# One kernel, one boundary moved: the next pair's turns between sampling and convolution

## The chip, the core and the metric

The program runs on one core of a Trainium2 chip. The metric is device time in microseconds for one execution, from start to end. Before the change the median of three runs is 12063.14 us (12062.09 to 12063.63).

## What is computed

Four residual layers stand one behind another on an input of 2 images, 192 channels, 96 x 96 pixels; each adds to x a function of its group-normalised self. The change touches the first layer alone. It is a pair of deformable 3 x 3 convolutions ("w" and "h") on 180 channels in 10 groups of 18:

```python
xr = conv1x1(x, w_reduce, b_reduce)
offs = conv1x1(xr, w_offset, b_offset)          # 2 x 180 channels of offsets
off_w, off_h = offs[:, :cm], offs[:, cm:]
f_w = deform_conv2d(xr, off_w, w_dcnw, b_dcnw)
f_h = deform_conv2d(xr, off_h, w_dcnh, b_dcnh)
f_avg = (f_w + f_h).mean(axis=(2, 3), keepdims=True)
attn = softmax(conv1x1(f_avg, w_attn, b_attn), axis=1)
f_dcm = attn[:, 0:1] * f_h + attn[:, 1:2] * f_w
return conv1x1(f_dcm, w_expand, b_expand)
```

`deform_conv2d` takes, for each pixel, group and tap, a sample of xr at a place that the offsets give (bilinear, between four neighbours), and multiplies the 180 x 9 samples of a pixel by the weights.

## The kernel before, in words

The stage of the change is `sample_and_convolve`. It works through 2 images x 72 tiles of 128 pixels. In a tile there are 2 convolutions x 10 groups = 20 blocks, numbered n; the loop body takes them in pairs (n, n + 1), 10 pairs to a tile, 1440 pairs in all. The body is written out for 12 tiles (`NBB` = 240 blocks), and each engine has its own copy of the loop, in an order written by hand; semaphores tie them together.

For a block the horizontal weights of the bilinear sample are made by ScalarE (`distance`, L831, and `hats`, L836, one of each per pair) out of offsets that SyncE loads, 864 KB a pair, into a ring of 8 slots (`HX`). TensorE samples (`sample`, L884): for each of 9 taps and each half of the array, one matmul with 64 columns of weights out of `HX` and 5 or 6 rows of xr. 18 matmuls make a block; the profile has two records for each. VectorE multiplies the result by the vertical weights (`weigh`, L1019); GpSimd (`halve`, L955) and VectorE (`quarter`, L1034; `sum_rows`, L1045) add the rows up. That gives `VA`: pixels on the partitions, 162 samples per block.

For the convolution the samples must lie on the partitions. TensorE turns `VA` in pieces of 128 columns (transposes against an identity, L912) into one PSUM bank, `PR`; VectorE copies them to `VT` (`unload`, L1005, L1008), which has two buffers; TensorE multiplies them by the weights (L925) and sums five pairs in `PF`. A group of five pairs has 13 pieces, 2, 3, 2, 3, 3. At the third pair of five (g = 2) two more turns (`turn_sum`, L893) take a finished sum of the tile before, and VectorE copies it out (`keep_sum`, L996).

TensorE's order in the body of pair n, with the waits in brackets, is:

1. the turns of pair n [L909: the sums of pair n are made; GpSimd says so as it passes L951],
2. the sampling of blocks n + 6 and n + 7 [each: L918, the PSUM buffer is free; L879, its hats are made],
3. the convolution of pair n [L920: VectorE has copied the turns of pair n; at g = 0 also L922: the sum before has been taken out of `PF`].

The first matmul of the convolution raises `s_free`. On it SyncE waits (L791) before each pair load (L794). SyncE's queue is in order: behind the tenth pair load of a tile stand the loads for a following tile (`row_loads`: L772 twice, L773; then L778), which VectorE needs for `rows` (L979, waiting at L977), and out of which ScalarE makes the vertical weights (`row_weights`, L847 and L850).

Of the kernel before, what the change touches and what calls it, by code (L numbers as in the profile page):

```python
# [15 lines left out]
NG, TAPS, CG = 10, 9, 18  # L16
# [681 lines left out]
def sample_and_convolve(nc, k):  # L698
# [9 lines left out]
    NB = 2 * NG  # L708
    NRB = 12
    NBB = NB * NRB  # L710
# [3 lines left out]
    LEN = TAPS * CG  # L714
    NPR = NG // 2
    pieces = [range(2 * LEN * g // 128, 2 * LEN * (g + 1) // 128) for g in range(NPR - 1)]
    pieces.append(range(2 * LEN * (NPR - 1) // 128, NCK))
    with Phase(nc, "dc") as p:
# [10 lines left out]
        VA = p.sb([128, 2, NG * LEN])  # L729
# [5 lines left out]
        PR = p.ps([128, 512])  # L735
# [10 lines left out]
        def depth(n):  # L746
            return ROWSOF[n // NB % 3]

        def loops(e, body):
            nw = e.value_load(k.FLAG[0:1, 0:1], min_val=1, max_val=NWIN)  # L750
            for b in range(B):
                for y2 in range(NT // NRB):
                    with e.Fori(0, nw) as w:
                        body(b, y2, w)

        with p.block() as blk:
# [115 lines left out]
            @blk.tensor  # L872
            def _(e):

                def sample(m):
                    i, j, g = m // NB % NRB, m % NB, m % NG
                    if j == 0 and i % 3 == 0:
                        e.wait_ge(s_xw[i // 3 % 2], 16).then_inc(s_xw[i // 3 % 2], -16)
                    e.wait_ge(s_hx, 1).then_inc(s_hx, -1)  # L879
                    nr = depth(m)  # L880
                    for t in range(TAPS):
                        for h in range(2):
                            o, first = 64 * h, BASES[i % 3][h] + t // 3
                            ins = e.matmul(PT[j % 2][o:o + 64, t // 3, t % 3 * nr * CG:(t % 3 + 1) * nr * CG],  # L884
                                           HX[:, m // 2 % RP, m % 2, t * 128 + o:t * 128 + o + 64],
                                           XW[:, i // 3 % 2, first:first + nr, g * CG:(g + 1) * CG],
                                           start=True, stop=True, tile_position=(0, o))
                    ins.then_inc(s_t, 1)

                def turn_sum(i, conv):  # L890

                    for h in range(2):
                        ins = e.transpose(PR[0:HM, (2 + h) * 128:(3 + h) * 128], ACC[:, i % 3, conv, h * HM:(h + 1) * HM],  # L893
                                          k.ident[:, :])
                    return ins

                for m in range(2):
                    sample(m)
                for m in range(2, LEAD):
                    e.wait_ge(s_pt, 1).then_inc(s_pt, -1)  # L900
                    if m % 2:
                        e.sem_inc(s_free, 1)
                    sample(m)
                e.wait_ge(s_w, 16).then_inc(s_w, -16)

                def body(b, y2, w):
                    for n in range(0, NBB, 2):
                        conv, g = n // NG % 2, n % NG // 2
                        e.wait_ge(s_va, 2).then_inc(s_va, -2)  # L909
                        for u, c in enumerate(pieces[g]):  # L910
                            o = min(128, NG * LEN - 128 * c)
                            ins = e.transpose(PR[0:o, u * 128:(u + 1) * 128],  # L912
                                              VA[:, n // NG % 2, 128 * c:128 * c + o], k.ident[:, :])
                        if g == 2:
                            ins = turn_sum((n - 14) // NB % NRB, conv ^ 1)
                        ins.then_inc(s_tr, 1)
                        for m in (n + LEAD, n + LEAD + 1):
                            e.wait_ge(s_pt, 1).then_inc(s_pt, -1)  # L918
                            sample(m % NBB)
                        e.wait_ge(s_vt, 1).then_inc(s_vt, -1)  # L920
                        if g == 0:
                            e.wait_ge(s_ff, 1).then_inc(s_ff, -1)  # L922
                        for u, c in enumerate(pieces[g]):
                            o = min(128, NG * LEN - 128 * c)
                            ins = e.matmul(PF[:, conv * CM:(conv + 1) * CM], VT[0:o, n // 2 % 2, u, :],  # L925
                                           WD[0:o, c, conv, :], start=(c == 0), stop=(c == NCK - 1),
                                           skip_group_check=True)
                            if u == 0:
                                ins.then_inc(s_free, 1)
                        if g == NPR - 1:  # L930
                            ins.then_inc(s_f, 1)

                loops(e, body)
                e.wait_ge(s_ff, 1).then_inc(s_ff, -1)
                turn_sum(NRB - 1, 1).then_inc(s_tr, 1)
                e.wait_ge(s_hx, AHEAD - LEAD).then_inc(s_hx, LEAD - AHEAD)
                e.wait_ge(s_va, 2).then_inc(s_va, -2)
                e.wait_ge(s_pt, 1).then_inc(s_pt, -1)

            @blk.gpsimd  # L940
# [27 lines left out]
            def _(e):  # L968
# [24 lines left out]
                def keep_sum(i, conv):  # L993
                    if conv == 0:
                        e.wait_ge(s_st[i], 16).then_inc(s_st[i], -16)
                    e.tensor_copy(FT[:, i, 2 * conv:2 * conv + 2, :].rearrange("p h x -> p (h x)"), PR[0:HM, 256:512])\  # L996
                        .then_inc(s_out, 1)
# [72 lines left out]
                weigh(5)  # L1070
                sum_rows(2)
                loops(e, body)
                e.wait_ge(s_tr, 1).then_inc(s_tr, -1)
                keep_sum(1, 1)
                e.wait_ge(s_half, 1).then_inc(s_half, -1)
                e.wait_ge(s_sum, 1).then_inc(s_sum, -1)
# [1639 lines left out]
```

## Time and profile before

| | before |
|---|---|
| median of the runs | 12063.14 us |
| the profiled execution's own time | 12053.83 us |
| its span, first to last instruction | 12051.9 us |
| mean granted clock of TensorE | 0.955 |
| TensorE, matmuls (PE) | 11074.3 us busy, 92% |
| TensorE, weight loads (PEld) | 8457.9 us busy, 70% |
| VectorE (DVE) | 9815.6 us busy, 81% |
| ScalarE (ACT) | 10353.3 us busy, 86% |
| GpSimd (POOL) | 5059.6 us busy, 42% |

The profile is of one execution, so its own time stands beside the median. PE are the matmuls and PEld the weight loads of the same engine; a weight load usually runs beside the matmul before it. The end of a matmul is modelled and lies later than the start of the next, so what one matmul costs in a row of them is the distance of the starts, and a record that is longer than the others of its group hides something. "[0.19 <-issue]" behind a row is idle time of that engine ahead of the instruction, and what ended it; "issue" is nothing that the profile shows. A name such as PEq or DVEq with a line is the engine's own queue: a wait that stands there.

### The profile page before, as it was taken

The page shows a single profiled execution, that of the slowest core. Times are in us where ns is not written, and L with a number is a line of the kernel's source. Part 1 is how long each engine was busy: PE and PEld are TensorE (multiplying, and loading weights), DVE is VectorE, ACT ScalarE, POOL GpSimd, SP SyncE. Part 2 cuts the span into 40 slices and gives each one's busy share as a digit, 9 for nine tenths or more (in the row PEclk, how much of TensorE's full clock was granted, in tenths as well). Part 3 has the DMA queues.
Part 4 walks back from the last instruction along what each step waited for, and adds up shares of the span by engine and source line. Part 5 has one row for each costly group of instructions (what it writes and reads, how often), then busy time and mean ns, then how long its engine had stood idle before and what let it go on. Part 6 is the DMA issues. An engine that isn't in the chain of part 4 may idle for free. (4 is left out here: it accounts for less than half of the span.)

```text
span 12051.9 us, 337397 instructions
## 1 busy us (share of the span) xinstructions
PE 11074.3 (92%) x133078; PEld 8457.9 (70%) x133078; DVE 9815.6 (81%) x14111; ACT 10353.3 (86%) x10426; POOL 5059.6 (42%) x3633
## 2 busy tenths in 40 slices
PE   6689999999999999999999999850899899999999
PEld 4389999999999999999999984420633455555555
DVE  4578888888888888888888886799878788888888
ACT  3299999999999999999999993596778899998998
POOL 0033333333333433343333430133200588888887
PEclk9899999999999999999999995985999899999999
DMA  6488888888888888888888888444544333333332
GB/s 165 129 223 213 214 218 217 218 214 211 215 214 214 217 216 219 218 219 216 215 216 215 219 205 198 136 163 132 171 150 156 116 101 102 108 101 103 101 101 85
DMA packets 818421, 2128.02 MB, mean 177 GB/s; under 512 B 145699, under 2 KB 414369, under 8 KB 674497
## 3 DMA queue, kind: packets, MB, share of 16 engines
q1 hardware_dynamic: 800912, 2072.13, 64.3%
q10 hardware_dynamic: 15120, 30.71, 0.7%
q8 instruction: 1080, 17.69, 0.7%
q14 instruction: 477, 3.90, 0.1%
q0 software_dynamic: 832, 3.59, 0.1%
HBM read 1782.85 MB, written 323.30 MB: 175 GB/s over the span
## 5 line engine op out<-in xcount | busy, mean ns | idle before, releaser
L884 PE MATMUL dc_p<-dc_t 96*64 96x90 f32 (+1 forms) x103896 | 4658.9, 247 | 144.9 <-issue 71.7
L884 PEld LDWEIGHTS dc_p<-dc_t 96*64 96x64 f32 x103896 | 4370.8, 136 | 418.1 <-issue 416.4
L955 POOL TENSOR_TENSOR dc_t<-dc_t 128x324 f32<-128x324 f32 (+1 forms) x2885 | 2591.8, 898 | 4028.3 <-DVEq L1043 2738.2
L1019 DVE TENSOR_TENSOR dc_t<-dc_p,dc_t 128x810 f32<-128x810 f32 (+1 forms) x2886 | 3043.5, 1055 | 896.4 <-DVEq L1016 861.1
L831 ACT ACTIVATE dc_t<-dc_t 96x2304 f32<-96x2304 f32 x1447 | 3189.0, 2204 | 105.6 <-ACTq L830 104.5
L836 ACT ACTIVATE dc_t<-dc_t 96x2304 f32<-96x2304 f32 x1446 | 3049.9, 2109 | 0.0
L2545 DVE TENSOR_TENSOR_SCAN ms_t<-ms_t,ms_p 128x512 f32<-128x512 f32 x1728 | 2127.0, 1270 | 283.7 <-PE ms_p L2487 203.7
L2461 POOL TENSOR_TENSOR ms_t<-ms_t 128x1536 f32<-128x1536 f32 x576 | 1987.9, 3456 | 503.3 <-DVE ms_t L2545 499.6
L2497 PE MATMUL ms_p<-ms_t,top_t 128*128 128x512 f32 x3456 | 1774.7, 596 | 0.0
L925 PE MATMUL dc_p<-dc_t 128*128 128x180 f32 (+1 forms) x7488 | 1536.5, 337 | 3.4 <-issue 2.0
L2487 PEld LDWEIGHTS ms_p<-top_t,ms_t 128*128 128x128 f32 x6912 | 850.9, 141 | 966.4 <-issue 693.8
L925 PEld LDWEIGHTS dc_p<-dc_t 128*128 128x128 f32 (+1 forms) x7488 | 1137.7, 190 | 177.7 <-issue 9.2
L2433 ACT ACTIVATE ms_t<-ms_t 128x384 f32<-128x384 f32 x2304 | 1222.2, 602 | 24.2 <-PE ms_p L2487 24.1
L2440 ACT ACTIVATE ms_t<-ms_t 128x512 f32<-128x512 f32 x1728 | 1114.1, 708 | 0.0
L2487 PE MATMUL ms_p<-top_t,ms_t 128*128 128x128 f32 x6912 | 1049.3, 275 | 56.4 <-DVE ms_t L2545 50.5
L1045 DVE TENSOR_TENSOR dc_t<-dc_t 128x324 f32<-128x324 f32 x1442 | 730.8, 507 | 0.0
L1005 DVE COPY dc_t<-dc_p 128x256 f32<-128x256 f32 (+1 forms) x1440 | 673.8, 468 | 11.7 <-DVEq L1000 7.5
L912 PE MATMUL dc_p<-top_t,dc_t 128*128 128x128 f32 (+1 forms) x3744 | 646.9, 273 | 0.6 <-issue 0.3
L979 DVE TENSOR_TENSOR dc_t<-dc_t 128x225 f32<-128x225 f32 (+1 forms) x580 | 410.2, 708 | 250.6 <-DVEq L977 250.4
L2497 PEld LDWEIGHTS ms_p<-ms_t,top_t 128*128 128x128 f32 x3456 | 522.2, 191 | 15.7 <-DVE ms_t L2555 11.4
L912 PEld LDWEIGHTS dc_p<-top_t,dc_t 128*128 128x128 f32 (+1 forms) x3744 | 496.2, 140 | 18.9 <-issue 1.4
L1034 DVE TENSOR_TENSOR dc_t<-dc_t 128x324 f32<-128x324 f32 x962 | 465.2, 484 | 0.4 <-issue 0.2
(258 smaller groups left out, 9527.7 us busy)
## 6 DMA issues: line engine op xcount, KB each, us to landing
dc_t<-sxd SPq DMA_DIRECT2D x1447, 864.0 KB, 6.1
ms_t<-bcd SPq DMA_DIRECT2D x576, 256.0 KB, 3.3
dc_t<-xrT SPq DMA_DIRECT2D x49, 675.0 KB, 9.7
kvd<-wk_t SPq DMA_DIRECT2D x18, 1536.0 KB, 5.1
szd<-mi_t SPq DMA_DIRECT2D x36, 768.0 KB, 4.4
xvd<-mi_t SPq DMA_DIRECT2D x36, 768.0 KB, 4.8
dld<-mi_t SPq DMA_DIRECT2D x36, 768.0 KB, 3.4
ms_t<-dld SPq DMA_DIRECT2D x36, 768.0 KB, 6.8
```

Source lines behind the costliest of these rows:

```text
L831: e.activation(HX[:, q % RP, :, :], HX[:, q % RP, :, :], ACT.Abs, bias=QX[:, 0:1]).then_inc(s_ab, 1)
L836: e.activation(HX[:, q % RP, :, :], HX[:, q % RP, :, :], ACT.Relu, bias=1.0, scale=-1.0)\
L884: ins = e.matmul(PT[j % 2][o:o + 64, t // 3, t % 3 * nr * CG:(t % 3 + 1) * nr * CG], HX[:, m // 2 % RP, m % 2, t * 128 + o:t * 128 + o + 6 ...
L912: ins = e.transpose(PR[0:o, u * 128:(u + 1) * 128], VA[:, n // NG % 2, 128 * c:128 * c + o], k.ident[:, :])
L925: ins = e.matmul(PF[:, conv * CM:(conv + 1) * CM], VT[0:o, n // 2 % 2, u, :], WD[0:o, c, conv, :], start=(c == 0), stop=(c == NCK - 1), sk ...
L955: e.tensor_tensor(ZH[:, n % 4, :, 0:m], z[:, :, 0:m], z[:, :, nr * CG - m:nr * CG], ALU.add)\
L1019: e.tensor_tensor(Zt[:, n % 4, 0:nr * LEN].rearrange("p (b m i) -> p b m i", b=3, i=CG), PT[n % 2][:, :, 0:3 * nr * CG].rearrange("p b (m ...
L2433: ins = e.activation(BU[:, i % RT, tb, :], UT[:, c % 2, tb, 0:DI], ACT.Copy, scale=UT[:, c % 2, tb, DI + n:DI + n + 1])
L2461: e.tensor_tensor(G[:, i % RG, :, :], HH[:, i % RH, :, :], CB[:, i % RB, :].unsqueeze(1).to_broadcast([128, ND, T]), ALU.mult).then_inc(s_ ...
L2487: ins = e.transpose(PB[:, d, tb * 128:(tb + 1) * 128], BU[:, i % RT, tb, d * 128:(d + 1) * 128], k.ident[:, :])
L2497: e.matmul(PY[:, d, :], k.ident[:, :], G[:, i % RG, d, :], start=(n == 0), stop=(n == NS - 1))\
L2545: e.tensor_tensor_scan(HH[:, i % RH, d, :], DA[:, i % RA, d, :], PB[:, d, :], CAR[:, n, d:d + 1], ALU.mult, ALU.add).then_inc(s_scan, 1)
```

## The change

The turns become a function of the pair, `turn(n)`. Ahead of the loop stands `turn(0)`. In the body of pair n, `turn(n + 2)` stands behind the two samplings and the wait for VectorE's copy, and ahead of the convolution of pair n. So the order is: sampling (n + 6, n + 7), turns (n + 2), convolution (n). The last pair's body turns what is in `VA` for the first pair of the next pass; behind the loop one wait for it is gone on TensorE, and VectorE takes two signals there in place of one. Nothing else is changed on the other engines.

```diff
+                def turn(n):
+                    conv, g = n // NG % 2, n % NG // 2
+                    e.wait_ge(s_va, 2).then_inc(s_va, -2)
+                    for u, c in enumerate(pieces[g]):
+                        o = min(128, NG * LEN - 128 * c)
+                        ins = e.transpose(PR[0:o, u * 128:(u + 1) * 128],
+                                          VA[:, conv, 128 * c:128 * c + o], k.ident[:, :])
+                    if g == 2:
+                        ins = turn_sum((n - 14) // NB % NRB, conv ^ 1)
+                    ins.then_inc(s_tr, 1)
+
+                turn(0)
+
                 def body(b, y2, w):
                     for n in range(0, NBB, 2):
                         conv, g = n // NG % 2, n % NG // 2
-                        e.wait_ge(s_va, 2).then_inc(s_va, -2)
-                        for u, c in enumerate(pieces[g]):
-                            o = min(128, NG * LEN - 128 * c)
-                            ins = e.transpose(PR[0:o, u * 128:(u + 1) * 128],
-                                              VA[:, n // NG % 2, 128 * c:128 * c + o], k.ident[:, :])
-                        if g == 2:
-                            ins = turn_sum((n - 14) // NB % NRB, conv ^ 1)
-                        ins.then_inc(s_tr, 1)
                         for m in (n + LEAD, n + LEAD + 1):
                             e.wait_ge(s_pt, 1).then_inc(s_pt, -1)
                             sample(m % NBB)
                         e.wait_ge(s_vt, 1).then_inc(s_vt, -1)
+                        turn((n + 2) % NBB)
                         if g == 0:
                             e.wait_ge(s_ff, 1).then_inc(s_ff, -1)
                         for u, c in enumerate(pieces[g]):
...
                 turn_sum(NRB - 1, 1).then_inc(s_tr, 1)
                 e.wait_ge(s_hx, AHEAD - LEAD).then_inc(s_hx, LEAD - AHEAD)
-                e.wait_ge(s_va, 2).then_inc(s_va, -2)
                 e.wait_ge(s_pt, 1).then_inc(s_pt, -1)
...
                 loops(e, body)
-                e.wait_ge(s_tr, 1).then_inc(s_tr, -1)
+                e.wait_ge(s_tr, 2).then_inc(s_tr, -2)
                 keep_sum(1, 1)
```

## Rows read from the trace of the kernel before

**Rows 1.** One line's instructions (ns min/median/max, first and last start); a stretch's busy time.

```profile
L884 PE MATMUL dc_p<-dc_t x103896: 237/240/415, 631.9 to 7217.5; 96*64 96x90 f32 x132, 96*64 96x108 f32 x68
...
core 0: us, PE busy (x) PEld busy (x) DVE busy (x) ACT busy (x) POOL busy (x), PEclk, DMA share, GB/s
1200.00:7000.00 5800.00, 5703.18 (x102013) 5292.82 (x102009) 4784.28 (x8011) 5532.36 (x3052) 2282.08 (x2543) 1.00 0.85 216
```

**Rows 2.** Timeline, an undisturbed pair: start us, us, engine, line, count [idle before].

```profile
4006.75 1.18 PE L925 MATMUL dc_p<-dc_t 128*128 128x180 f32 x6
...
4007.76 0.49 PE L912 MATMUL dc_p<-top_t,dc_t 128*128 128x128 f32 x3
...
4008.18 2.83 PEld L884 LDWEIGHTS dc_p<-dc_t 96*64 96x64 f32 x72 [0.19 <-issue]
4008.19 3.01 PE L884 MATMUL dc_p<-dc_t 96*64 96x90 f32 x72
...
4009.96 1.00 DVE L1019 TENSOR_TENSOR dc_t<-dc_p,dc_t 128x810 f32<-128x810 f32 x1 [0.48 <-DVEq L1016]
...
4011.13 1.18 PE L925 MATMUL dc_p<-dc_t 128*128 128x180 f32 x6
```

**Rows 3.** Convolution matmuls: a pair's first alone, all of 1200:7000, their group (mean ns).

```profile
L925 PE MATMUL dc_p<-dc_t x1: 420/420/420, 4011.1 to 4011.1; 128*128 128x180 f32 x1
...
L925 PE MATMUL dc_p<-dc_t x6614: 313/316/669, 1202.6 to 6998.6; 128*128 128x180 f32 x180, 84*128 84x180 f32 x15
...
L925 PE MATMUL dc_p<-dc_t 128*128 128x180 f32 x6614 | 1356.6, 337 | 3.4 <-issue 2.0 <-PEq L922 0.8 <-PEq L920 0.3
```

**Rows 4.** Turns in a later stage: timeline, one first turn, all turns of a line.

```profile
10349.83 0.49 PE L2477 MATMUL ms_p<-top_t,ms_t 128*128 128x128 f32 x3
...
10350.42 0.55 PE L2477 MATMUL ms_p<-top_t,ms_t 128*128 128x128 f32 x3
...
L2477 PE MATMUL ms_p<-top_t,ms_t x1: 327/327/327, 10350.4 to 10350.4; 128*128 128x128 f32 x1
...
L2487 PE MATMUL ms_p<-top_t,ms_t x6912: 272/273/476, 9429.4 to 12026.5; 128*128 128x128 f32 x198
...
10000.60 0.60 PE L2487 MATMUL ms_p<-top_t,ms_t 128*128 128x128 f32 x4
10001.04 1.02 PE L2497 MATMUL ms_p<-ms_t,top_t 128*128 128x512 f32 x2
```

**Rows 5.** Timeline, a pair with row work: GpSimd passing L951, and the convolution.

```profile
2304.78 0.77 POOL L955 TENSOR_TENSOR dc_t<-dc_t 128x324 f32<-128x324 f32 x1 [0.61 <-POOLq L951]
...
2305.87 1.18 PE L925 MATMUL dc_p<-dc_t 128*128 128x180 f32 x6
```

**Rows 6.** Timeline at a tile's start: convolution, pair load, row loads, and who waits.

```profile
2288.54 1.18 PE L925 MATMUL dc_p<-dc_t 128*128 128x180 f32 x6
...
2289.21 0.30 SPq L794 DMA_DIRECT2D dc_t<-sxd  x1
...
2289.56 1.64 SPq L772 DMA_DIRECT2D dc_t<-oyd  x2
...
2297.06 0.39 DVE L979 TENSOR_TENSOR dc_t<-dc_t 128x225 f32<-128x225 f32 x1 [2.13 <-DVEq L977]
...
2298.78 0.45 PE L884 MATMUL dc_p<-dc_t 96*64 96x90 f32 x6 [0.27 <-PEq L879]
```

**Rows 7.** Waits, 1200 to 7000 us: us in total, times, longest.

```profile
PE dc_p L884 <- issue: 62.9, 74, 2.5
PE dc_p L884 <- PEq L879: 28.4, 44, 2.8
...
DVE dc_t L979 <- DVEq L977: 211.1, 127, 4.6
...
ACT dc_t L831 <- ACTq L830: 87.7, 112, 3.9
```

**Rows 8.** Timeline of ScalarE, two pairs without row weights between.

```profile
4030.06 2.20 ACT L831 ACTIVATE dc_t<-dc_t 96x2304 f32<-96x2304 f32 x1
...
4034.18 2.20 ACT L831 ACTIVATE dc_t<-dc_t 96x2304 f32<-96x2304 f32 x1
```

## Prediction

> **What bounds the kernel now.** I first asked where the changed code runs. The matmuls of the sampling run from 631.9 to 7217.5 us [rows 1], so this stage is 6586 us, 55% of the span; the chain that ended last lies wholly in a later stage and says nothing of it. The stage is 1440 turns of one loop (2 images x 72 tiles x 10 pairs), 4.57 us each. A "pair" is one pass of TensorE: turns of pair n, two samplings for pair n+6, convolution of pair n.
>
> Second, the busy time in the middle of the stage [rows 1]: TensorE 5703 of 5800 us (98%), ScalarE 95%, VectorE 82%, at a granted clock of 1.00 (the 2.4 GHz level). A busy matmul engine can still be waiting inside its records, so third I read one undisturbed pair [rows 2]. Its groups follow each other without a gap: convolution at 4006.75, turns at 4007.76, sampling at 4008.19, next convolution at 4011.13: 4.38 us. VectorE, which needs the sampling's result, waits for TensorE (0.48 us idle before L1019). So in such a pair TensorE's own instructions set the time, and a nanosecond taken from them is taken from the pair.
>
> Fourth, what those instructions lose. Sampling loads weights of 64 columns into half the array, turns and convolution weights of 128 columns into all of it. At each change of that size the load of the first weights can't go beside the matmul before it. It shows twice per pair: 0.19 us without a weight load before the sampling [rows 2], and a first matmul of the convolution that is recorded with 420 ns where the median of its group is 316 [rows 3]. That is 104 ns a pair. The group's mean of 337 ns says the same: 21 ns x 6614 records = 139 us, over 6614/5.2 = 1272 pairs 0.109 us (each matmul has two records; a convolution has 2 or 3 blocks, 2.6 on average).
>
> **The change, part by part.** No instruction is added in the loop. The 13 turns of a group of five pairs (and the two turns of the finished sum, L893) move from behind the convolution to ahead of it, one pair's worth earlier; before the loop stands turn(0), and behind it one turn more (0.4 us, once).
>
> (1) *Sampling to turns, in place of sampling to convolution.* The change of size is the same, but the weights loaded in the open are now those of a turn. This boundary isn't in the trace undisturbed. The nearest row is in a later stage: there turns of the same shape (128x128 f32) follow a 16-row block, another change of size. Three turns take 0.49 us when they follow a full-size matmul and 0.55 us behind the small block; the first of the latter is recorded with 327 ns where the median of such turns is 273 [rows 4]. So a turn's load in the open costs 54 ns. Bounds: 54 (that row) to 104 (the convolution's); I take 54, as it is the same instruction.
>
> The Trainium skill, in TensorE: Matmul & The Clock Gate, section LDWEIGHTS (loading the stationary operand), says that the time of a weight load goes by its columns, P/1.2 ns, whatever else is loaded. Turns and convolution have 128 columns both, 107 ns each, and by that rule this exchange would be worth nothing. The convolution's 104 ns agree; the turn's 54 ns do not, and I go by them.
>
> (2) *Turns to convolution, in place of convolution to turns.* The convolution's first load must fit under the last turn. The nearest row: four turns start at 10000.60 and the full-size matmul behind them at 10001.04, 0.44 us or 0.11 us a turn [rows 4], as between turns. Hidden, so 0; in the open it would be 104 ns more.
>
> (3) *Convolution to sampling, in place of turns to sampling.* Again a change of size, the same sampling weights: the 0.19 us before them stay. Taken as 0; 0.02 us either way, the spread of that gap, is within the range.
>
> Sum on TensorE: 104 - 54 = 50 ns a pair x 1440 = **72 us** (79 with 0.109).
>
> (4) *The waits that move.* The wait for the turn's input (L909) comes earlier by a convolution, right behind the wait for VectorE's copy (L920), and the sampling is queued behind both. Its input is there when GpSimd passes L951. A tight case, a pair with row work on VectorE: GpSimd goes on at 2304.78, the new place of the turn is where the convolution stood, 2305.87 [rows 5]. That is 1.1 us of margin. Cost 0. The convolution's own input, the copy of the last turns, is a whole pair old; VectorE gets the next turns earlier than it has time for them.
>
> (5) *What the later convolution releases.* Its first matmul gives SyncE the leave for the next pair load, and behind that load, in order, stand the row loads of the next tile. With two turns ahead, that matmul ends 54 + 2 x 109 - 104 = 0.17 us later. These loads are late already: convolution at 2288.54, pair load at 2289.21, row load at 2289.56, and VectorE waits 2.13 us for them at 2297.06; TensorE then waits 0.27 us [rows 6]. Over 5800 us VectorE waits there 211.1 us, once in each of 127 tiles, but TensorE only 28.4 us, in 44 of them [rows 7]: the rest is slack. The wait grows by 0.17, plus 0.05 for the pair between that gets shorter, plus 0.05 less slack: 0.27 us. At 50 tiles (44 of 127, scaled to 144) that is 14 us; tiles just below the threshold join, so I take 64: **17 us**. Bounds 0 and 144 x 0.27 = 39.
>
> (6) *The other waits of TensorE*, 62.9 us in 74 pieces whose releaser the profile doesn't show [rows 7]. A faster engine meets them earlier, by up to three pairs' gain, 0.15 us: 0 to 84 x 0.15 = 13 us, I take **6**.
>
> Net: -72 + 17 + 6 = -49 us. The profiled execution took 12053.8 us (span 12051.9), so 12005 there; the median of the runs is 9.3 us above that execution, and 12063.1 - 49 = **12014 us**. With the bounds: -79 to -72 + 39 + 13 = -20, so 11984 to 12043.
>
> **The rivals.** *Columns alone.* A turn's load in the open costs what the convolution's does, 104 ns; TensorE gains nothing, the row loads are still later: 12063 + 17 = 12080. For it: both have 128 columns. Against: 327 over 273 ns [rows 4]. Chance 0.07.
>
> *Another engine takes over.* ScalarE is 95% busy. It starts a pair's first function at 4030.06 and the next at 4034.18: 4.12 us [rows 8], and the row weights come on top. If it can't go faster the gain is swallowed: about 12050. For it: 95%. Against: 87.7 us of its idle time are waits for pair loads (L830) [rows 7], which TensorE's pace releases, and in ordinary pairs TensorE doesn't wait for it. Chance 0.10.
>
> *Slower: the convolution's first load isn't hidden behind a turn.* The place is the boundary of (2). Then both first loads are in the open, 54 + 104 against 104 now: +54 ns x 1440 = +78, with the row loads +95: 12158. It decides from a step of more than 109 + 50 ns between the last turn and the first convolution matmul. Against it is the 0.11 us of [rows 4]; for it, that the full-size matmul there has 512 columns, not 180. Chance 0.06.
>
> *The turn comes before its input.* TensorE would stand at L909 with the samplings behind it. It needs the 1.1 us of (4) to be used up. In tiles with late rows that is thinkable: a wait of 0.5 us in one pair of ten would be +72 us and undo the gain; 12063 to 12090. Chance 0.03, on the slow side.
>
> **How the numbers follow.** The forecast, 12014, has 0.74; its own range is 11984 to 12043, nearly all of it faster by more than 0.2%. That is 24 us, about what a measurement of this kernel can tell from no change. Faster is below 12039, so 0.74. Same: takeover 0.10 and most of the columns rival, 0.05; 0.15. Slower: 0.06 + 0.03 + 0.02 = 0.11. For the range I take the forecast's and the takeover's case, 11985 to 12060; about 0.82.
>
> **What would show it.** The first convolution matmul at the group's 316 ns, its mean falling from 337 to 316, and the first turn of a pair at 327 instead of 273, in a pair of 4.33 where it is 4.38 now. Step (5): VectorE's wait at L977 up from 211 us to about 240, TensorE's idle time at L884 up by some 15 to 25. Wrong: a first turn above 375 ns, a first convolution matmul above 370, waits at L909, or unchanged pairs with ScalarE at 98%.

## The result, and the profile after

The changed kernel takes 12043.84 us (median of 22 runs, 12010.07 to 12074.45); the kernel before takes 12066.32 us beside it (22 runs, 12047.50 to 12081.10). The ratio is 0.9983, 95% interval 0.9976 to 0.9989: 20 us faster (13 to 29), where 49 were forecast. The sign held, but more than half of the forecast gain is missing. The time lies in the stated range, 11985 to 12060 us, but just outside the forecast's own bounds, 11984 to 12043. The range was drawn up to 12060 for the case that ScalarE takes over, and that did not happen: that the time lies in it is luck. The profiled execution took 12010.07 us, the fastest of all; two more under the profiler took 12021.30 and 12027.90 us, and a second one of the kernel before 12045.17 us.

TensorE's own instructions did nearly what was forecast. In the changed kernel the convolution is L931, the turns are L911, the sampling is still L884. Its timeline over two undisturbed pairs, the columns as in [rows 2]:

```profile
3980.35 0.55 PE L911 MATMUL dc_p<-top_t,dc_t 128*128 128x128 f32 x3
3980.73 1.08 PE L931 MATMUL dc_p<-dc_t 128*128 128x180 f32 x6
3981.74 3.01 PE L884 MATMUL dc_p<-dc_t 96*64 96x90 f32 x72
3984.69 0.44 PE L911 MATMUL dc_p<-top_t,dc_t 128*128 128x128 f32 x2
3984.96 1.08 PE L931 MATMUL dc_p<-dc_t 128*128 128x180 f32 x6
3985.97 3.01 PE L884 MATMUL dc_p<-dc_t 96*64 96x90 f32 x72
```

Six convolution records take 1.08 us where [rows 2] have 1.18, and three turns 0.55 us: the 0.06 us that [rows 4] showed for turns behind a change of size. From sampling to sampling, with two turns and three convolution blocks between, it is 4.23 us here. The same composition in the kernel before began at 4008.19 [rows 2] and ended, in the same view, with

```profile
4012.46 0.45 PE L884 MATMUL dc_p<-dc_t 96*64 96x90 f32 x6
```

which is 4.27 us. By groups, convolution and turns of the changed kernel from 1200 to 7000 us (count | busy us, mean ns | idle before):

```profile
L931 PE MATMUL dc_p<-dc_t 128*128 128x180 f32 x6648 | 1232.9, 317 | 1.5 <-issue 0.8 <-PEq L928 0.4
L911 PE MATMUL dc_p<-top_t,dc_t 128*128 128x128 f32 x3323 | 645.1, 295 | 4.1 <-issue 2.3 <-PEq L908 1.7
```

The mean of a convolution matmul fell from 337 ns [rows 3] to 317, that of a turn rose from 273 to 295: 22 ns x 3323 records over 1278 pairs, 57 ns for the first of a pair. From the start of a pair's first convolution matmul to the next it is 155 ns, where the others take 152; it was 257. Taking each of the 30 positions in a cycle of three tiles at its undisturbed length, the pairs of a cycle fell from 133.17 to 131.81 us, 45 ns a pair, 65 us in the stage.

The waits took part of that back. Waits of the same stretch, TensorE, then VectorE, then ScalarE (us in total, times, longest), to read against [rows 7]:

```profile
PE dc_p L884 <- issue: 65.5, 75, 2.2
PE dc_p L884 <- PEq L879: 53.3, 76, 1.8
...
PE dc_p L911 <- PEq L908: 1.7, 3, 0.9
...
DVE dc_t L984 <- DVEq L982: 247.7, 128, 4.7
...
ACT dc_t L831 <- ACTq L830: 71.1, 104, 2.1
```

VectorE waits 248 us for the row loads where it waited 211, and TensorE stands ahead of a sampling 76 times where it was 44, 53 us for 28. The turns' new wait for their input (L908) is there three times in 1278 pairs.

How VectorE's wait becomes TensorE's shows in the tile of [rows 6]. Behind the row work that began at 2297.06, VectorE's next multiplication is

```profile
2297.37 0.99 DVE L1019 TENSOR_TENSOR dc_t<-dc_p,dc_t 128x810 f32<-128x810 f32 x1
```

It ends at 2298.36; GpSimd then signals that the PSUM buffer is free (L948, at 2298.47 in the trace), and the sampling starts at 2298.78. The wait carries the name L879, the wait for ScalarE's hats, only because that one stands last ahead of a sampling. In all 44 such waits of the kernel before and all 76 of the changed one the signal that came last is GpSimd's, and 42 and 68 of them end within 2.5 us of a row instruction for which VectorE had waited.

The time of the stage itself (first to last record) and the waits in it, added up from the distances of matmul starts that exceed by over 40 ns those of the same two in an undisturbed pair (waits and clock without the stage's first 30 us or so):

| traces of | stage us | ahead of a sampling | inside a sampling | clock at 1.2 GHz, us |
|---|---|---|---|---|
| kernel before, two | 6588, 6588 | 36, 42 | 91, 83 | 58, 51 |
| changed kernel, three | 6559, 6553, 6561 | 69, 60, 64 | 89, 91, 95 | 38, 61, 44 |

In the stage, then, the traces show 31 us of gain: 65 from shorter pairs, 25 lost ahead of samplings, the rest in small pieces, some 5 us of it inside samplings. The second and third execution of the changed kernel are longer than the first by time outside the stage, which takes 5450, 5467 and 5465 us there (kernel before: 5464 and 5455).

### The profile page after: what moved, and what is told of

It reads as the page before. It is cut to its first block and busy times, and to the rows that moved or that the text cites. A ratio compares the mean times of both kernels' runs of the same rounds, so it can differ in the third digit from the quotient of the medians.

```text
span 12008.1 us, 337401 instructions
## 1 busy us (share of the span) xinstructions
PE 10988.1 (92%) x133080; PEld 8349.2 (70%) x133080; DVE 9783.4 (81%) x14111; ACT 10352.8 (86%) x10426; POOL 5088.2 (42%) x3633
## 5 line engine op out<-in xcount | busy, mean ns | idle before, releaser
L884 PE MATMUL dc_p<-dc_t 96*64 96x90 f32 (+1 forms) x103896 | 4651.8, 247 | 178.6 <-PEq L879 97.5
L884 PEld LDWEIGHTS dc_p<-dc_t 96*64 96x64 f32 x103896 | 4364.3, 136 | 499.5 <-issue 498.3
L960 POOL TENSOR_TENSOR dc_t<-dc_t 128x324 f32<-128x324 f32 (+1 forms) x2885 | 2620.3, 908 | 3968.7 <-DVEq L1048 2681.4
L931 PE MATMUL dc_p<-dc_t 128*128 128x180 f32 (+1 forms) x7488 | 1389.5, 317 | 2.1 <-issue 1.5
L931 PEld LDWEIGHTS dc_p<-dc_t 128*128 128x128 f32 (+1 forms) x7488 | 1144.0, 191 | 5.0 <-issue 4.5
L911 PE MATMUL dc_p<-top_t,dc_t 128*128 128x128 f32 (+1 forms) x3746 | 727.6, 295 | 4.2 <-issue 2.3
L911 PEld LDWEIGHTS dc_p<-top_t,dc_t 128*128 128x128 f32 (+1 forms) x3746 | 379.6, 139 | 177.0 <-issue 8.5
```

Of the source, the lines that this page charges most:

```text
L960: e.tensor_tensor(ZH[:, n % 4, :, 0:m], z[:, :, 0:m], z[:, :, nr * CG - m:nr * CG], ALU.add)\
```

## The experiments

Two theories stood at first. **Row loads**: TensorE's gain is real, and the later leave for SyncE's loads gives part of it back. **Elastic waits**: whatever TensorE saves beyond some 20 us, other waits take, wherever the leave is raised.

**The leave on the first turn.** The changed kernel, `s_free` raised 0.09 us earlier than in the kernel before:

```diff
+                        if u == 0 and release:
+                            ins.then_inc(s_free, 1)      # on the first turn
...
-                            if u == 0:
-                                ins.then_inc(s_free, 1)  # on the first convolution matmul
```

> The changed kernel, but the leave for SyncE's next pair load (s_free) is raised by the first turn of the pair and no longer by the first matmul of the convolution. That record ends 0.33 us behind the start of the turns, where the kernel before raised it 0.42 us behind the start of the convolution, so the loads leave 0.09 us earlier than before the change. Theory (row loads): TensorE's own work is some 46 ns a pair shorter, 66 us, and what the change gives back is the later leave for the row loads; with the leave back in its place the whole comes through: 60 to 75 us faster than the kernel before (ratio 0.994 to 0.995), VectorE's wait for the row loads at 200 to 230 us between 1200 and 7000 us, against 248 in the changed kernel. Rival (elastic waits): whatever TensorE saves beyond some 20 us is taken by its other waits, wherever the leave is raised: ratio 0.998, as the changed kernel.

Measured: 12037.20 us against 12076.04, ratio 0.9965 (0.9955 to 0.9975), 42 us faster. That is twice the gain of the change and still short of the 60 us that the first theory wanted. VectorE's wait was back at 214 us, but of TensorE's 65 us 23 were missing. So the later leave costs, and it isn't all. The trace cannot show where the 23 went: it is of the slowest of the eleven runs (12070.85 us), and in it the waits with no releaser alone are 98 us where the traces of the changed kernel have 66 to 72.

**The later leave alone.** The kernel before, with `if u == 1` in place of `if u == 0` ahead of the raise:

> The kernel before with the leave raised by the third of the convolution's matmul records instead of the first, 0.3 us later; nothing else is changed, no matmul is longer or shorter. It is the price of a late leave by itself. Theory (row loads): VectorE's wait at L977 grows from 211 to about 250 us, TensorE's waits by some 40 us: ratio 1.002 to 1.004. Rival (elastic waits): 1.000, since the leave isn't what the change lost its gain by.

Measured: 12095.14 us, ratio 1.0016 (1.0007 to 1.0024), 19 us slower with not one matmul changed. The waits of the stretch answer to it:

```profile
PE dc_p L884 <- PEq L879: 45.8, 72, 1.8
...
DVE dc_t L979 <- DVEq L977: 247.6, 127, 3.6
```

VectorE's wait is that of the changed kernel (248 us), by 0.3 us of lateness alone, and 72 waits ahead of a sampling stand where there were 44. The rival of elastic waits said 1.000 and falls for this part. The theory's 40 us were twice too many. The price is 19 us for 0.30 us, so about 11 us for the 0.17 us of the change.

**The early leave**, in both kernels: the raise goes to the first sampling matmul of the pair, some 3 us earlier, once for each order of the turns.

```diff
+                            if release and t == 0 and h == 0:
+                                ins.then_inc(s_free, 1)
                     ins.then_inc(s_t, 1)
...
-                            sample(m % NBB)
+                            sample(m % NBB, release=m == n + LEAD)
```

> The changed kernel with the leave for the next pair load raised by the first sampling matmul of the pair, some 3 us ahead of the convolution. The slot of the ring was sampled a pair before. Theory (row loads): VectorE's wait for the row loads, 1.7 us a tile before the change, goes to nearly nothing, and with it TensorE's waits that follow from it (28 us between 1200 and 7000 us before the change, 53 behind it): 66 + 32 = about 98 us faster than the kernel before, ratio 0.991 to 0.993. Rival (elastic waits): ratio 0.998, the row wait gone and TensorE's idle time moved to other places.

> The kernel before with the same early leave (first sampling matmul), its turns where they were. Theory (row loads): only the waits that follow from late row loads go, about 32 us (28.4 us scaled from 5800 us to the stage): ratio 0.997 to 0.998; and the difference to the changed kernel with early leave is TensorE's own 66 us. Rival (elastic waits): 1.000.

Measured: with the change 11899.04 us, ratio 0.9858 (0.9842 to 0.9874); without it 11926.25 us, 0.9874 (0.9860 to 0.9889). Both theories missed. Without the change the early leave is worth 152 us, nearly five times the 32 that the first theory gave it, and the two orders lay only 27 us apart, where it wanted 66. Further executions of the three kernels give the spread:

> The changed kernel as it is, a second execution under the profiler. The first one took 12010 us, the fastest of 22, where their median is 12044; so what a usual execution loses isn't in that trace. Theory (row loads): TensorE's waits ahead of a sampling (L884 on L918 and L879) are larger here, above 69 us in the stage, and those inside a sampling stay near 89. Rival (code): the waits inside a sampling, where no semaphore stands and each ends 1.2 to 1.7 us behind a packet of the instruction queue, grow to 110 to 130 us, and the granted clock falls more often with them. Second rival (elsewhere): the sampling stage takes 6559 us as before and the time is lost in other stages.

> The same kernel a third time, for the spread: by each theory the part that grows with the time of the execution is the cause of it.

> The kernel before, a second execution under the profiler, for the spread of its waits: the first took 12054 us, its runs 12047 to 12099. Theory (row loads): waits ahead of a sampling near 36 us in the stage, those inside it near 91. Rival (code): waits inside the sampling are less spread than in the changed kernel.

> The changed kernel with the early leave, a second execution under the profiler; the first took 11870 us, the fastest of 4 (to 11917). Row loads aren't late in it. Theory (row loads): nothing is left to give the gain back, so the stage is within 10 us of the 6410 us of the first. Rival (code): it is 20 to 40 us longer, by waits inside the sampling. Second rival (elsewhere): the difference lies outside the stage.

Those of the changed kernel and of the one before stand in the table above. For the changed kernel the first theory missed: the waits ahead of a sampling are not above the 69 us of the first trace. So did its rival, code: those inside a sampling are 91 and 95 us, not 110 to 130. The second rival, other stages, held: what makes these executions longer than the first lies there. From trace to trace of one kernel the stage varies by 8 us, the waits inside a sampling by 8, and it is the waits ahead of a sampling that part the changed kernel (60 to 69) from the one before (36, 42). The changed kernel with the early leave took 11893.67 us, its stage 6428 us where the first trace had 6410; its waits inside a sampling were 47 us for 37 and its time at the low clock 34 us for 7. The row loads are in time in both, so they can't be the cause of those 18 us, which lie between the 10 of the first theory and the 20 to 40 of its rival.

**The row loads alone.** To part them from the pair loads, only they go forward, past five pair loads in SyncE's order (the expectation says six), for eleven tiles of twelve, in both kernels; the leave stands as it was in each.

```diff
-                        row_loads(i, b, ti, y)
+                        if i == 0:
+                            row_loads(i, b, ti, y)
...
+                            if q == 4 and i + 1 < NRB:
+                                row_loads(i + 1, b, e.snap(t0 + w + (y + 1) * NWIN), y + 1)
```

> The changed kernel with the leave where the change has it; only the row loads of the next tile are issued six pairs earlier in SyncE's order (not for the first of 12 tiles). It parts the lateness of the row loads from that of the pair loads. Theory (row loads): the waits ahead of a sampling, 60 to 69 us in three traces of the changed kernel, go but for a twelfth; against the kernel before, TensorE's own 66 us and the 39 us of such waits there come through, less some 10 us of other waits: about 95 us faster, ratio 0.991 to 0.993, and 50 to 60 us faster than the kernel before with the same edit. Rival (elastic waits): the difference to the kernel before with the same edit stays at 20 to 30 us, as between the two kernels with the early leave (11899 and 11926 us).

> The kernel before with the same earlier row loads. Theory (row loads): the 36 to 42 us of waits ahead of a sampling go, nothing else: ratio 0.996 to 0.998. If instead the early leave brought its 1.3% by the pair loads and the code that shares their queues, this one stays at 0.997 and the early leave is more than row loads.

> The changed kernel with the early leave, timed again beside the next one, since four runs of each gave 27 us between them where TensorE's own instructions differ by 66. Theory (row loads): 50 to 60 us faster than the kernel before with the early leave. Rival (elastic waits): 20 to 30 us.

> The kernel before with the early leave, timed again beside the last one: 11926 us within 5 us by either theory, as four runs of it gave 11921 to 11927.

Measured: with the change 11891.31 us (11880 to 11902), ratio 0.9863 (0.9847 to 0.9880); without it 11941.57 us (11938 to 11959), 0.9906 (0.9889 to 0.9922). They are 50 us apart, and no run of one reaches the other. With the row loads out of the way the change brings 50 of its 65 us; with them as they were, 20. The early leave, timed again, gave 11888.81 and 11928.37 us, 40 us apart: between the 50 to 60 of the first theory and the 20 to 30 of the other. The two sizes expected of the early row loads, 95 and some 39 us, were too small; they brought 165 and 113.

The waits of the kernel before with early row loads, TensorE's and VectorE's:

```profile
PE dc_p L887 <- issue: 27.5, 41, 2.5
PE dc_p L928 <- PEq L923: 0.8, 1, 0.8
...
DVE dc_t L982 <- DVEq L980: 8.9, 9, 1.7
```

and of the changed kernel with them:

```profile
PE dc_p L887 <- issue: 27.2, 40, 2.5
PE dc_p L914 <- PEq L911: 2.9, 5, 0.8
...
DVE dc_t L987 <- DVEq L985: 10.2, 10, 1.8
```

Nothing is left ahead of a sampling but a few us, in either order. And the waits with no releaser went from 62.9 us [rows 7] to 27.5, though no semaphore stands there. By starts, those inside a sampling are 40 and 42 us in these two traces where they were 83 to 95, and the clock was at 1.2 GHz for 7 and 10 us. Moving three small loads was thus worth 113 us in the kernel before (0.94% of its 12057), where the waits that I had counted for them were 39: those 39, some 47 us inside the samplings, and about 24 by the clock (last section).

## Why the prediction was wrong

**What bounds the kernel**: held. In undisturbed pairs TensorE's own instructions set the time, and the pair became shorter by what they lost.

**(1) Sampling to turns**: held but for its size. A turn's first load in the open costs 57 ns where 54 were taken from another stage, and the convolution's 104 ns are gone, but for 3 ns on the way to its second matmul. It is 45 ns a pair, 65 us for 72. The 337 to 316 of the convolution that I asked for came as 337 to 317.

The rival *columns alone* is out, as a turn's load in the open costs 57 ns here and not 104. By the rule of the Trainium skill, TensorE: Matmul & The Clock Gate, section LDWEIGHTS (loading the stationary operand), the loads of turns and convolution, both of 128 columns, take the same time; the traces of both stages show 54 to 57 ns against 104 for f32 data, and the measurement decides.

**(2), (3), (4)**: held. Nothing is in the open between turn and convolution (a mean of 317 leaves room for none), the gap ahead of the sampling stayed at 0.20 us, and L908 waits in three pairs.

**(5) What the later convolution releases**: the right mechanism, and the step that failed, by its size. I took 17 us, 0.27 us in 64 tiles; between the two kernels it cost 25 us of waits ahead of samplings in the traces, and 30 us by the runs: 50 us of gain with early row loads, 20 without. The 0.27 us was about right: VectorE's wait rose from 1.66 us a tile to 1.94 (in the other two traces to 1.85 and 1.87). What I had too small is the number of tiles in which that reaches TensorE. The part of the 0.17 us of lateness, 11 us, agrees with the run with the later leave (19 x 0.17 / 0.30). The other part is the saved time that cannot come through where a load sets the pace. Between the leave and the landing of the rows lies a time that no faster matmul shortens, 5.4 us from issue to landing in the median; the pairs that TensorE runs meanwhile get shorter, and only its wait longer. With the leave put back, 23 us were still held back by this together with (6).

**(6) The other waits**: 6 us forecast. With early row loads, where (5) is gone, 65 - 50 = 15 us are missing. With 11 for the lateness, that leaves 45 - 15 - 11 = 19 us for the part of (5) that I had at 6. So the sum was -65 + 30 + 15 = -20, not -72 + 17 + 6. The split of the 45 rests on differences of medians, each with some 10 to 20 us of uncertainty: 19 us is more than 0.10 us in all 144 tiles would give (14), and the run with the leave on the first turn leaves only 23 - 15 = 8. That the row loads hold most of the 45 rests on 20 against 50 us.

The upper bounds were there, 39 and 13 us, and their sum would have given -20, if with 72 where 65 came. I took the middle because 44 of 127 tiles waited. But the tiles just below the threshold were many: VectorE waits in 127 tiles, 1.7 us in the mean, and TensorE's slack is nearly of that size, as only 28 of the 211 us reached it. So 0.3 us moved 32 tiles over it in the first trace (44 to 76; the others show 49, and 66 and 73), not the 14 that I had added.

**The rivals.** ScalarE did not take over: it is 96% busy (5563 of 5800 us), still waits 71 us for pair loads where it waited 88, and none of TensorE's 76 waits ahead of a sampling ended with its signal. The convolution's first load is hidden, the turn's input is in time. The prediction called a gain of less than 24 us the same time, with a chance of 0.15, and the 20 us fall there. What happened lies between the forecast and the rival that the gain is swallowed; the swallower is not another engine at its limit but a load's latency.

**Open.** The three traces of the changed kernel show 31 us of gain in the stage, the 22 timed runs 20 (13 to 29) in all. The profiled executions of both kernels are faster than their medians, those of the changed one by 16 to 34 us, so the last 10 us are in no trace. The orders with the early leave differ by 27 and 40 us in two series, with 60 and 43 in the stage by the traces of each series; why the changed order's runs spread more (11867 to 11917 against 11917 to 11934) was not settled either.

## What to carry to other kernels

Before a saving on the bounding engine is counted once per turn of a loop, look for the stretches of that loop in which a transfer that the engine itself released sets the pace: there the saving is lost, and a release that moves later costs besides. Count the near misses too: when the mean wait is as long as the slack, a small shift moves many turns over the edge, so take a value near the upper bound (30 of at most 39 us here, where I took 17). And a wait named in a side engine's list (211 us of VectorE's, of which 39 us a stage were visible as TensorE's) can be worth three times its visible share, 113 us: issuing those loads five pair loads earlier, or raising the leave at the first sampling matmul, took the changed kernel to 1.4% below the kernel before, against 0.2% for the change alone.

## What the hardware showed that was not expected

**Waits inside a sampling end behind a packet of code.** They stand between matmuls of one block, where the program has no wait. One of them in the kernel before, on TensorE's timeline:

```profile
1357.82 0.69 PE L884 MATMUL dc_p<-dc_t 96*64 96x90 f32 x12
1361.05 1.30 PE L884 MATMUL dc_p<-dc_t 96*64 96x90 f32 x15 [2.54 <-issue]
```

and the DMA queues (packets, MB, share of 16 engines) from 1358.3 to 1361.1, within that wait:

```profile
q1 hardware_dynamic: 421, 0.92, 113.1%
q8 instruction: 1, 0.02, 2.4%
```

One packet of the instruction queue, 16 KB, lies in it. Of 66 such waits of over 0.5 us in this trace each ends 1.2 to 1.9 us behind the end of a packet of that queue, with a median of 1.47 us; in the other traces it is 1.0 to 1.9 us for every one. Such packets come every 7 us in the mean (828 in 5800 us), so that waits at other times would not all end so close behind one. These are waits for code, as far as times can tell; no run changed the code alone. Why fewer of them come when the row loads are early (39 over 0.5 us where there were 66) is not shown; the loads around them are the same bytes at other times.

**The clock makes a wait longer.** Right behind that wait the granted clock fell. Busy time by engine and granted clock of the two stretches, the columns as in [rows 1]:

```profile
1357.00:1361.20 4.20, 1.66 (x22) 1.37 (x22) 2.54 (x6) 4.20 (x4) 1.53 (x2) 0.99 1.07 298
1361.20:1364.60 3.40, 3.40 (x49) 3.40 (x48) 1.38 (x2) 3.40 (x4) 0.00 (x0) 0.51 0.29 75
```

TensorE was idle for 2.5 us, and the next 3.4 us went at the 1.2 GHz level with the engine busy throughout: some 1.7 us more (the 60 matmul records from 1361.05 on took 4.1 us up to the convolution; at the pace of the sampling in [rows 2], 2.94 us for 72, it would be 2.45). The stage of the kernel before had 58 and 51 us at that level in its two traces, mostly behind waits of about 2 us, and 7 with the row loads early: half of the difference, about 24 us, is part of the 113 (an estimate, by the 1.7 us in 3.4 above).

**Two first loads of 128 columns differ.** An f32 turn's takes 54 to 57 ns in the open and an f32 matmul's 104, which is the whole of this change.
